# One stream of 88 attention bodies in place of four runs of 22

### What does this kernel compute?

```python
inds_list = [window of 10 in each of 4 space-filling-curve orders]      # per batch, N = 1024 points
def _get_graph_features(feats, inds_list, perm, W_lin, b_lin, k=K):
    ...
        gf = jnp.concatenate([broadcast(center), neigh - center], axis=-1)
    ...
    x16 = x.astype(jnp.float16).astype(jnp.float32)
    qh = x16.reshape(B * N, k, nheads, headdim)
    scores = jnp.einsum('bihd,bjhd->bhij', qh, qh) / np.float32(np.sqrt(headdim))
    attn = jax.nn.softmax(scores, axis=-1)
    out = jnp.einsum('bhij,bjhd->bihd', attn, qh).reshape(B * N, k, total)
    fused = out @ W_lin.T + b_lin
    ...
g1 = _get_graph_features(f0, inds_list, perm1, W_lin1, b_lin1)
h1 = _lrelu(_instance_norm(jnp.einsum('oc,bnkc->bonk', W_conv1, g1), (2, 3)))
feats1 = h1.max(axis=-1)
g2 = _get_graph_features(feats1.transpose(0, 2, 1), inds_list, perm2, W_lin2, b_lin2)
h2 = _lrelu(_instance_norm(jnp.einsum('oc,bnkc->bonk', W_conv2, g2), (2, 3)))
feats2 = h2.max(axis=-1)
h3 = jnp.einsum('oc,bcn->bon', W_conv3, jnp.concatenate([feats, feats1, feats2], axis=1))
x = x + _lrelu(_instance_norm(h3, (2,)))
```

### What does the change do?

The four runs become one stream of 88 bodies, numbered u. `fs`, `fc`, `hc`, `fh` and the maxima get a second buffer (in the weight ring, in the memory of `wlin`, and in freed parts of the arena), and run r uses buffer r % 2. The load of the next run's sorted rows and centres, its transposes and its centre products move into the old run, before its last three bodies. Statistics and output of a run are taken in the first bodies of the next. On TensorE, bodies around a change of run with the same layer on both sides are in loops, as the middle bodies were. VectorE, ScalarE and GpSimd are unrolled over all bodies. `x` is written by two instructions per body, each waiting for half of the values of two bodies ago, and the scores wait for each half. The masks' two products of 128 columns of weights become eight of 32. The order of a TensorE step is changed. Scatters for runs 2 and 3 are three a body from body 4 on, instead of two a body from body 2. In the third run the softmax's norm goes from GpSimd to VectorE. The first weight chunk is loaded after the last `x`, since its ring slot holds the second `fs`.

```diff
+        fs = (fs, ring[:, 0, 0:2 * FSW].rearrange("p (t n) -> p t n", t=2))
+        fc = (fc, ring[:, 2, 2 * N:4 * N].rearrange("p (t n) -> p t n", t=2))
...
+        hc = (arena[:, hc_off:hc_off + N], wlin[:].rearrange("p w l n -> p (w l n)"))
+        mxw = (mx_off, mx_off, mx_off, mx_off - 2 * N)
...
-                if r:
-                    sp.wait_ge(S["xt_ready"], BODIES * r)
-                    sp.wait_ge(S["c16_ready"], r)
+                if r == 1:
+                    sp.wait_ge(S["ctx_ps"], 32)
+                elif r:
+                    sp.wait_ge(S["xt_ready"], 2 * BODIES * (r - 1))
+                    sp.wait_ge(S["c16_ready"], r - 1)
...
+        def xt_body(pool, u):
+            r, t = divmod(u, BODIES)
...
+            for f in range(2):
+                if u >= 2:
+                    old = layer_of(u - 2)
+                    pool.wait_ge(S["y_done"], y_count(u - 2, old) + banks(old) // 2 * (f + 1))
+                lo = n0 + HALF * f
+                dst = xt[:, u % 2, :, KW * HALF * f:KW * HALF * (f + 1)].rearrange("p t (n k) -> p t n k", k=KW)
...
+                nc.gpsimd.tensor_tensor(dst[:, :, skip:HALF, :], win(r, lo + skip, HALF - skip),
+                                        centre(r, lo + skip, HALF - skip), ALU.subtract).then_inc(S["xt_ready"], 1)
+        def norm_on_pool(u):
+            return u // BODIES == RUNS - 1
...
+            for v in range(ALL):
+                r, t = divmod(v, BODIES)
+                if norm_on_pool(v):
+                    norm(pool, v)
+                if v + 2 < ALL:
+                    xt_body(pool, v + 2)
+                if r and t == 0:
                     powers(1 + r, OUTC[(r - 1) // B])
...
+                    first, each = (0, 2) if r == 0 else (4, 3)
+                    for j in range(each * (t - first), each * (t - first + 1)):
+                        if 0 <= j < METHODS * NBLK:
+                            scatter(pool, r + 1, j)
...
+            def step(u, par, layer=None, features=0):
...
+                    turn_rows(u - 1, 1 - par, at(u - 1), features)
...
+                    turn_probs(u, par)
...
+                    scores(u + 2, par, at(u + 2))
...
+                    values(u + 1, 1 - par, nxt, 0)
+                    values(u + 1, 1 - par, nxt, 1)
...
+                    attend(u, par, at(u))
+                if not last:
+                    for i in range(2, banks(nxt)):
+                        values(u + 1, 1 - par, nxt, i)
...
+            def next_run(r):
+                for q in range(4):
+                    sorted_transposes(pe, r, q)
+                centre_output(r, 0)
+                centre_output(r, 1)
+                pe.wait_ge(S["hc_ready"], 2 * r + 2)
...
+            for u in range(3):
+                step(u, u % 2)
+            steps(3, BODIES - 3)
+            next_run(1)
+            steps(BODIES - 3, BODIES + 3)
+            batch_features(0)
+            steps(BODIES + 3, 2 * BODIES - 3, 1)
+            next_run(2)
+            for u in range(2 * BODIES - 3, 2 * BODIES + 3):
+                step(u, u % 2)
+            batch_features(1)
+            steps(2 * BODIES + 3, 3 * BODIES - 3, 2)
+            next_run(3)
+            steps(3 * BODIES - 3, 4 * BODIES - 3)
+            for u in range(4 * BODIES - 3, ALL):
+                step(u, u % 2)
```

More of the change, by code:

```diff
@@ L106, in build @@
         hc_off = used[0]
-        hc = take(N)
+        take(N)
         mx_off = used[0]
@@ L289, in build, with layer_of, banks, y_count @@
         block = ctx.enter_context(nc.Block())
-        def banks(r):
-            return OUTC[r // B] // 32
         def tile_at(layer, g, j):
             return 4 * g + j if layer else 8 * (g % 2) + 4 * (g // 2) + j
[L298 to L303, removed]
+        def layer_of(u):
+            return u // (B * BODIES)
+        def banks(layer):
+            return OUTC[layer] // 32
+        def y_count(u, layer):
+            return banks(0) * u if not layer else banks(1) * u - (banks(1) - banks(0)) * B * BODIES
         @block.sync
@@ L370, in _ @@
             sorted_in(0)
-            stream(0, 1)
-            for r in range(1, RUNS):
+            centres_in(1)
+            sorted_in(1)
+            for r in range(2, RUNS):
+                sp.wait_ge(S["feat_ready"], r - 1)
+                sp.dma_start(feat_d[1][64 * (r - 2):64 * (r - 1), :], f0[0:64, :]).then_inc(S["feat_out"], 16)
+                centres_in(r)
                 sorted_in(r)
[L374 to L378, removed]
             earlier_in(0)
             earlier_in(1)
+            sp.wait_ge(S["xt_ready"], 2 * ALL)
+            stream(0, 1)
             sp.wait_ge(S["fsT_ps"], 4 * RUNS)
@@ L445, in norm, with win, centre @@
[L445 to L449, removed]
+        def win(r, lo, cnt):
+            base, width, off = fsw[r % 2]
+            return bass.AP(tensor=base, offset=off + lo, ap=[[width, P], [FSW, 2], [1, cnt], [1, KW]])
+        def centre(r, lo, cnt):
+            base, width, off = fcw[r % 2]
+            return bass.AP(tensor=base, offset=off + lo, ap=[[width, P], [N, 2], [1, cnt], [0, KW]])
@@ L450, in norm @@
+        def norm_on_pool(u):
+            return u // BODIES == RUNS - 1
+        def norm(pool, u):
+            pool.wait_ge(S["recip_ready"], u + 1)
+            pr = p_sb[:, u % 2, :, 0:TROWS]
+            nc.gpsimd.tensor_tensor(pr, pr, rsum[:, u % 2, 1].unsqueeze(2).broadcast_to([P, 16, TROWS]), ALU.mult)\
                 .then_inc(S["norm_done"], 1)
@@ L493, in _ @@
             pool.wait_ge(S["wp_low"], 1)
[L494 to L500, removed]
-                    powers(1 + r, OUTC[(r - 1) // B])
[L502 to L508, removed]
-                if r + 1 < RUNS:
[L513 to L525, removed]
+            xt_body(pool, 0)
+            xt_body(pool, 1)
+            for v in range(ALL):
[5 more added lines that the diff above has]
+                if r and t == 0:
+                    powers(1 + r, OUTC[(r - 1) // B])
+                if r + 1 < RUNS:
+                    first, each = (0, 2) if r == 0 else (4, 3)
+                    for j in range(each * (t - first), each * (t - first + 1)):
+                        if 0 <= j < METHODS * NBLK:
+                            scatter(pool, r + 1, j)
             powers(1 + RUNS, OUTC[1])
@@ L635, in _, with centre_output @@
             pe.wait_ge(S["wp_ev"], 1)
-            for t in range(2):
-                sorted_transposes(pe, 0, t)
+            for q in range(4):
+                sorted_transposes(pe, 0, q)
             ctx_groups(pe, CTX_OPEN, 31)
-            for r in range(RUNS):
-                layer, b = divmod(r, B)
+            def centre_output(r, h):
+                layer = r // B
                 O = OUTC[layer]
[L642 to L662, removed]
@@ new lines, in centre_output @@
+                pe.wait_ge(S["c32_ready"], r + 1)
+                if r:
+                    pe.wait_ge(S["fsT_ev"], 4 * r + 3 + h)
+                lo, cols = 512 * h, 512 if layer or not h else 512 - HALF
+                for q in range(0, P, O):
+                    sh = HALF if q else 0
+                    for t in range(2):
+                        mm = nc.tensor.matmul(ps_pt[q:q + O, h, 0:cols], wc[layer][:, t, :],
+                                              c32[r][:, N * t + lo + sh:N * t + lo + sh + cols], start=t == 0, stop=t == 1)
@@ new lines, in centre_output, with scores @@
+                mm.then_inc(S["hc_ps"], 1)
+            def scores(u, par, layer):
+                first, second = (2 * u + 1, 2 * u + 2) if isinstance(u, int) else (nc.snap(2 * u + 1), nc.snap(2 * u + 2))
+                free = u if isinstance(u, int) else nc.snap(u)
+                pe.wait_ge(S["wp_low"], 1)
+                pe.wait_ge(S["xt_ready"], first)
+                if not isinstance(u, int) or u:
+                    pe.wait_ge(S["sub_done"], free)
+                for j in range(4):
@@ L663, in scores @@
                     for hb in range(2):
                         q = slice(64 * hb, 64 * hb + 64)
-                        nc.tensor.matmul(ps_s[:, 0, hb, 0:256], maskl[q, :], maskr[q, :], start=True, stop=False,
-                                         skip_group_check=True)
+                        nc.tensor.matmul(ps_s[32 * j:32 * j + 32, 0, hb, 0:256], maskl[q, :], maskr[q, :], start=True,
+                                         stop=False, skip_group_check=True)
+                for half in range(2):
+                    if half:
+                        pe.wait_ge(S["wp_low"], 1)
+                        pe.wait_ge(S["xt_ready"], second)
@@ L788, in _ @@
-                with pe.Fori(3, BODIES - 3, 2) as t:
-                    step(t, 1)
-                    step(t + 1, 0)
-                for t in range(BODIES - 3, BODIES):
-                    step(t, t % 2)
-                turn_rows(BODIES - 1, 1)
```

(139 more changed lines are left out.)

436 lines of the change are left out of this document (142 added, 294 removed).

### What does the profiler show before the change?

The page is one execution under the profiler, slowest core; times in us unless marked ns, Lnnn a source line. Parts: engine busy times, 40 slices in busy tenths (PEclk is TensorE's granted clock), DMA queues, the critical chain, the costliest instruction groups (busy, mean ns, idle before and its releaser), DMA issues.

```text
span 1401.9 us, 53167 instructions
## 1 busy us (share of the span) xinstructions
PE 1215.1 (87%) x23633; PEld 770.5 (55%) x23633; DVE 673.8 (48%) x1707; ACT 514.3 (37%) x1110; POOL 408.3 (29%) x338
## 2 busy tenths in 40 slices
PE   3999968796689679967898697899899999899996
PEld 1444434675477457755776244345677774444543
DVE  4588863688678757754676332100444430100202
ACT  0352112454355446654665022011455550011420
POOL 0274711683378258834453000000000000000100
PEclk9999989898889899998999899999999999999997
DMA  8121211002000100050000574485000006777460
GB/s 357 37 85 36 71 46 63 14 15 66 15 13 16 61 17 12 12 135 22 2 0 2 174 260 157 179 295 216 30 1 1 1 0 242 264 294 295 182 240 15
DMA packets 22763, 138.12 MB, mean 99 GB/s; under 512 B 4784, under 2 KB 9776, under 8 KB 15488
## 3 DMA queue, kind: packets, MB, share of 16 engines
q1 hardware_dynamic: 17328, 127.60, 25.2%
q0 software_dynamic: 5328, 8.95, 1.9%
HBM read 130.74 MB, written 5.80 MB: 97 GB/s over the span
## 4 chain that ended last, share of the span: by engine, by line
PE 55%; issue 15%; POOL 14%; DVE 10%; ACT 3%; DMA 2%; POOLq 0%; DVEq 0%; SPq 0%; ACTq 0%
POOL arena L443 7%; PE ps_o L835 7%; PE ps_s L835 6%; PE ps_s L696 4%; PE ps_s L986 4%; POOL sorted_d L418 3%; PE ps_vh L899 3%; PE ps_s L899 3%; PE ps_vh L1022 3%; PE ps_o L1022 2%; PE ps_pt L1011 2%; PE ps_pt L725 2%; DVE arena L1504 2%; PE ps_vh L568 2%; PE ps_s L674 2%
## 5 line engine op out<-in xcount | busy, mean ns | idle before, releaser
L1166 ACT ACTIVATE arena<-ps_s 128x512 f32<-128x512 f32 x264 | 150.1, 597 | 174.1 <-PE ps_s L696 173.8
L696 PE MATMUL ps_s<-wph,arena 64*30 64x64 f16 (+1 forms) x11264 | 171.9, 209 | 30.9 <-issue 24.2
L443 POOL TENSOR_TENSOR arena<-arena 128x960 f16<-128x960 f32 (+1 forms) x84 | 163.5, 1946 | 74.1 <-PE ps_s L696 73.5
L696 PEld LDWEIGHTS ps_s<-wph,arena 64*30 64x30 f16 x11264 | 142.9, 95 | 63.6 <-issue 53.2
L418 POOL DMA_INDIRECT sorted_d<-arena,rowidx x128 | 125.2, 978 | 32.1 <-issue 31.7
L462 POOL TENSOR_TENSOR small<-small 128x1 f32<-128x1 f32 (+1 forms) x11 | 6.1, 557 | 434.6 <-DVE small L1392 420.6
L725 PE MATMUL ps_pt<-arena 128*30 128x64 f32 (+1 forms) x2816 | 88.6, 260 | 18.9 <-issue 16.9
L835 PE MATMUL ps_o<-ring,arena 128*128 128x512 f32 x208 | 94.6, 609 | 0.3 <-ACT arena L1228 0.3
L835 PE MATMUL ps_s<-ring,arena 128*128 128x512 f32 x208 | 92.8, 599 | 0.0
L725 PEld LDWEIGHTS ps_pt<-arena 128*30 128x30 f32 x2816 | 64.9, 114 | 30.2 <-issue 22.4
L449 POOL TENSOR_TENSOR arena<-arena,rsum 128x480 f32<-128x480 f32 x44 | 44.3, 1007 | 102.8 <-DVE rsum L1613 102.4
(11 more groups left out here) (332 smaller groups left out, 2085.8 us busy)
## 6 DMA issues: line engine op xcount, KB each, us to landing
ring<-in_wstream SPq DMA_DIRECT2D x50, 2048.0 KB, 7.9
arena<-feat_d SPq DMA_DIRECT2D x18, 256.0 KB, 10.4
ring<-in_wstream SPq DMA_DIRECT2D x4, 1024.0 KB, 7.7
arena<-keys_d POOLq DMA_DIRECT2D x2, 2048.0 KB, 9.3
vals<-in_wstream SPq DMA_DIRECT2D x1, 2048.0 KB, 19.4
arena<-in_wstream SPq DMA_DIRECT2D x1, 2048.0 KB, 25.2
sorted_d<-arena,rowidx POOLq DMA_INDIRECT x128, 2.2
arena<-in_wgate SPq DMA_DIRECT2D x1, 548.0 KB, 4.1
```

Source lines behind the costliest of these rows:

```text
L443: nc.gpsimd.tensor_tensor(dst, win(n0, BP), centre(n0, BP), ALU.subtract).then_inc(S["xt_ready"], 1)
L696: mm = nc.tensor.matmul(bank[32 * qd:32 * qd + TROWS, jj * O:(jj + 1) * O], xt[q, par, k, TROWS * a:TROWS * (a + 1)], wph[layer][q, k, hl, :],
L1166: nc.scalar.activation(y_sb[:, par, 512 * i:512 * i + 512], y_bank[i % 2], ACT.Copy, scale=1.0 / WSCALE)\
```

### How fast was the old version?

| | |
|---|---|
| time, median of 3 runs | 1406.01 us (1403.93 to 1408.84) |
| profiled execution: time, span | 1403.74 us, 1401.9 us |
| granted TensorE clock over the span | 0.951 |
| PE busy | 1215.1 us (87%) |
| VectorE busy | 673.8 us (48%) |
| ScalarE busy | 514.3 us (37%) |
| GpSimd busy | 408.3 us (29%) |
| chain that ended last | PE 55%, issue 15%, POOL 14%, DVE 10%, ACT 3%, DMA 2% |
| GpSimd's write of x (L443) on that chain | 7% of the span |

### Faster or slower?

The edit cost 0.69% of the run time.

The changed kernel takes 1415.3 us (median of 6 runs, 1408.06 to 1420.87) against 1405.68 us before on the same chip: a ratio of 1.0069 with a 95% interval of [1.0035, 1.0103]. It is slower, by about 10 us; the whole interval lies above 1. The profiled execution spans 1414.6 us against 1401.9 us.

The account below looks back on a forecast made before the run. The prediction took GpSimd to set the pace of steady bodies, with drains at three changes of run. Terms: 1406 - 36 (drains) + 10 (third scatter) - 10 (x in halves) = 1370 us, range 1338 to 1394.

Parts of the forecast that it names:

- what stays is 12 us a change: At each change of run, transposes, centre products with ScalarE's copies and cold bodies stay on TensorE: 12 us, 36 in all.
- three drains: Pipeline drains at the three changes of run, said to lose about 24 + 25 + 23 = 72 us.
- three scatters in run 1: GpSimd's body becomes 2.0 + 3 x 1.2 = 5.6 us for eleven bodies, a loss of some 10 us.
- the norm on VectorE pays for the third scatter: Third of the four runs: moving the norm to VectorE was to offset the third scatter; no separate size given.
- x in halves: Bodies that GpSimd doesn't fill, mostly run 3: writing x in halves shortens the chain, a gain of 8 to 12 us.
- The rival that was named: GpSimd-bound 5.6 us bodies in runs 1 and 2 plus cold unrolled TensorE code outweigh the drains: about 1415 us; slower 0.06.

Follow-up runs that it names:

- run 0: Not a follow-up: first of the attention part's four runs of 22 bodies; bodies 7 to 15 take 36.1 us before the change, 39.5 after.
- run 1: Not a follow-up: second of the attention part's four runs of 22 bodies; bodies 29 to 37 take 35.4 us before the change, 44.0 after.
- run 2: Not a follow-up: third of the attention part's four runs of 22 bodies; bodies 51 to 59 take 43.4 us before the change, 45.7 after.
- run 3: Not a follow-up: last of the attention part's four runs of 22 bodies; bodies 73 to 87 take 75.7 us before the change, 74.7 after.

### Why the prediction of 1370 us was wrong

The forecast was 36 us faster; the kernel came out 0.7% slower (1415.3 against 1405.68 us). The main cause: the new order of a step and three scatters a body made bodies longer, and this cost more than the joined runs brought. With the old order and two scatters put back, and everything else of the change kept, the ratio goes from 1.0069 to 0.987 (1389.88 us against 1410.96 us on that chip). In the profiles the 88 bodies (22 a run, of 48 points each) then take 22.7 us less: 6.5 us in the first seven, 9.4 us around the first change of run, 10.1 us in the steady bodies of the second and third run, and 3.4 us more elsewhere. In that kernel the first six scatters of those two runs write rows of the other batch, since their own aren't there yet: it shows what the third scatter costs and can't be used as it is.

By the starts of the softmax exponentials, one a body, the changed kernel leaves the attention part 12.5 us later: 5.1 us from the first seven bodies, 3.5, 8.6, 2.3 and -1.0 us from steady bodies of runs 0 to 3, 6.9 us ahead of the first and behind the last body, and -12.8 us from the three changes of run.

- **The step that failed: "what stays is 12 us a change".** I took 72 us as lost in three drains and let 36 of it stay, for TensorE's transposes, centre products and cold bodies. The changes gained 13 us and not 36, so that by this count some 20 us a change stayed: the first lost 5.3, the second gained 0.5, the third 17.6. With the old order and two scatters they gain 19 us. VectorE's casts, copies and normalising, which I had counted in the drain and left out of what stays, are on the chain again, between bodies (2.06, 1.23, 1.40, 1.45, 1.93 us at the first change). With 13 of the 23 us of such VectorE work left out the kernel gained 1.2%, 12 us of the profiled span. TensorE code run for the first time has a part that isn't settled: three more first passes of a two-body loop cost 0.4%, which is not clear of the noise, and 2.4 to 4.8 us each in the trace. TensorE's waits for nothing visible fell at the third change from 13.1 to 3.4 us, and went from 12.0 to 9.7 and from 9.9 to 14.3 us at the other two.
- **The term that was missing: the order of a step.** The prediction priced buffers, scatters and halves, and gave the reordered step nothing. In the changed kernel a ring of rows copied, rows turned, probabilities turned and copied, exponential, sums, norm, row maximum takes 4.97 us a body in run 0, where GpSimd's work had set 4.5 us. Part of the ring is a collision and not order: in every second body the norm took 1.46 to 1.50 us instead of 0.66, while GpSimd wrote x. Putting the exponential ahead of the copy on ScalarE alone gave back 0.6% (ratio 1.0009), the collision in run 0 with it; the old order on TensorE and ScalarE 0.9% (0.9979). Most of the latter lies in the first seven bodies, which take 46.9 us instead of 54.2, and around the first change, 91.7 instead of 99.9. The granted clock in the first seven bodies is 0.85 with the old order and 0.65 with the new one; what the clock and what the waits cost there wasn't separated.
- **Right in size, in part by luck: three scatters in run 1.** Forecast: 5.6 us a body and a loss of some 10 us over eleven bodies (the rates named, 5.6 and 4.5 us, give 12). Measured: 5.5 us a body with GpSimd full, 8.6 us over eight bodies. With two scatters and the new order kept, those bodies take 4.95 us, since then the ring binds; with both put back, 4.84 us; with x written whole as well, 4.42 us, as before the change. So some 3 of the 8.6 us are the halves of x, which the forecast had not charged there.
- **Wrong: "the norm on VectorE pays for the third scatter" in run 2.** Bodies there went from 5.43 to 5.71 us. GpSimd was relieved of a norm of 1.0 us and given a scatter of 1.2 us a body, and two halves of x take it 2.08 us in place of 1.88. With two scatters they take 5.45 us.
- **x in halves: a gain, but not of the size and place forecast.** Forecast: 8 to 12 us, mostly in run 3. Writing x whole in the changed kernel made it 2.0% slower (1.0267), some 28 us: with the new order the last values come so late that GpSimd waits for them, and the steady bodies of run 3 alone take 12 us more. With the old order and two scatters put back the halves gain 0.9%, some 12 us. That number is the forecast's by luck: run 3 gives 1 us of it, and the largest part, 7 us, comes from run 2, where the whole write of x also holds up VectorE's norm.
- **The rival that was named** (1415 us) met the time and half of the cause: bodies bound by GpSimd, yes. Cold code in the unrolled bodies was not priced by any run; in the last bodies, which are straight code, 2.10 and 2.96 us of TensorE's waits for nothing visible stand on the chain, where the kernel before has 0.47 and 0.35. The order of the step was not in it.

What stays open: after the order and the scatters are put back, the first two changes of run still take 90 and 101 us (94.6 and 97.1 before the change), and the second is then longer than in the changed kernel (96.5). VectorE's work and first passes are part of that; centre products, ScalarE's copies and the low clock weren't separated.

### What carries over to other kernels?

When stages are joined into one stream, add up for each engine what the stream gets extra per body, and then walk one body's ring through all engines in the new order. Removing the wait ahead of a drain removes that wait only: side work that stood on the chain behind it stands on it again, between bodies. Price a reordering by the waits that it puts in series, also where an engine's own share of busy time is low. When two limits lie close together, undo them together as well as one by one: alone the two edits gave 0.9% and 0.6%, together 2.0%.

### What did the runs show of the hardware?

VectorE's norm and GpSimd's write of x hold each other up. The norm (128x480, with both inputs in SBUF) takes 0.66 us alone. Timeline of the kernel with the old order and two scatters put back, VectorE (norm: L1617) and then GpSimd:

```profile
288.37 1.28 DVE L1617 TENSOR_TENSOR arena<-arena,rsum 128x480 f32<-128x480 f32 x1
...
287.11 2.03 POOL L462 TENSOR_TENSOR arena<-arena 128x480 f16<-128x480 f32 x2
289.29 1.21 POOL L429 DMA_INDIRECT sorted_d<-arena,rowidx  x1 [0.15 <-issue]
```

And with x written whole as well, in run 2 (norm: L1615):

```profile
548.26 1.85 DVE L1615 TENSOR_TENSOR arena<-arena,rsum 128x480 f32<-128x480 f32 x1
...
547.73 1.87 POOL L460 TENSOR_TENSOR arena<-arena 128x960 f16<-128x960 f32 x1 [1.50 <-PE ps_s L708]
549.76 1.21 POOL L429 DMA_INDIRECT sorted_d<-arena,rowidx  x1 [0.16 <-issue]
```

The norm ends 0.51 us after the write of x in both cases (289.65 against 289.14, 550.11 against 549.60): most of it ran only once the write was over, and so it takes 1.28 or 1.85 us. The scatter behind the write takes 1.21 us instead of 0.97. It goes the other way too: in the kernel before, a write of x that started 0.20 us after a norm (304.82 and 304.62 us) took 2.19 us, and the norm 0.66; the next write, which started as a norm ended, took 1.89. Whether this happens depends on where the two fall in a body. In run 0 of the kernel with the old order and two scatters put back, VectorE's instructions follow each other on the chain without a gap to speak of, 4.69 us a body with 1.28 us of norm in it; with x whole the norm takes 0.66 us and a body 4.34 us. The Trainium skill, "SBUF — State Buffer", section "Who interferes with whom", says that a VectorE instruction with two SBUF inputs contends with a GpSimd instruction that reads SBUF, and calls the lock on the shared ports exclusive; these rows agree.

TensorE's granted clock was 0.59 from 232 to 270 us and 0.69 from 352 to 413 us in the changed kernel, where TensorE keeps stopping for other engines and for nothing visible, and 1.00 from 283 to 317.8 us. Its two levels (1.2 and 2.4 GHz) show in single rows: four turned probabilities (L719) take 0.85 us at 238 us and 0.45 us at 287 us. Chain of the changed kernel in the first bodies:

```profile
238.62 0.85 PE ps_pt L719 x4
...
242.07 2.07 issue
```

The 2.07 us of issue stand in one of the first bodies, straight code that runs once. The Trainium skill, "Runtime: NRT & Kernel Launch", section "Instruction fetch mechanics", says that the fetch of straight code is hidden and that a taken branch whose target is not at hand stalls. That the 2.07 us are a fetch is an inference; if they are, the trace does not agree for straight code. For a loop it does not contradict: an added loop's first pass shows 2.12 us of issue.
